# Second layer of a decoder: flips of four batches a slot later, wider steps for later batches, the last batch's norms together

## The diff under test

Cross-attention units of batches 1 to 4 in the second layer are flipped four slots after their scores and valued five slots after, and the output projection `yx` of these batches comes a slot later, with `after_x`, `sx` and `norm_x` behind it. From batch 3 to 6, `ya` comes two slots behind `ta` where it came one behind, and `after_a`, `sa`, `norm_a` and `xx` follow later. Of the last batch, `ta` comes two slots earlier and ahead of the other jobs of its slot, with `ya`, `after_a`, `sa` and `norm_a` close behind; `after_x` of batch 4 is put two slots further back. A buffer of `probs` is no longer the unit's number modulo four but the one given up first, and the waits on it follow. In TensorE's row the rule for values is kept: they come at the end of a slot that scores an "x" unit, at its beginning otherwise.

```diff
--- before.py
+++ after.py
@@ -46,6 +46,8 @@
 X_SCALE = XD ** -0.5
 FLIP_LAG = 3
 VALUE_LAG = 4
+
+LATER = range(1, 5)
 RING = 4
 PAIRED = (True, True)
 
@@ -80,6 +82,7 @@
         self.ring = nth % RING
         self.turn, self.side, self.side_nth = None, None, None
         self.bank, self.before = None, None
+        self.place, self.over, self.later = None, None, 0
 
 
 class Job:
@@ -137,10 +140,26 @@
             u.side = "s" if layer or u.kind == "a" else "v"
             u.side_nth = sides[u.side]
             sides[u.side] += 1
-            slots[u.nth + FLIP_LAG].flipped = u
-            slots[u.nth + VALUE_LAG].valued = u
+            u.later = int(layer == 1 and u.batch in LATER)
+            slots[u.nth + FLIP_LAG + u.later].flipped = u
+            slots[u.nth + VALUE_LAG + u.later].valued = u
     lay_scores(layer, units, slots)
+    lay_probs(units)
     return units, slots
+
+
+def lay_probs(units):
+
+    last = {i: None for i in range(RING)}
+
+    def given_up(i):
+        u = last[i]
+        return -1 if u is None else u.nth + (FLIP_LAG + u.later if u.turn is not None else 1)
+
+    for u in units:
+        u.place = min(last, key=given_up)
+        u.over = last[u.place]
+        last[u.place] = u
 
 
 def lay_scores(layer, units, slots):
@@ -212,20 +231,32 @@
             free = at(1)
             put(jobs, free, "va", k)
             out = last + 3
+
+            wide, final = 3 <= k < BATCHES - 1, k == BATCHES - 1
+            if final:
+                out = last + 1
             put(jobs, out, "ta", k)
-            put(jobs, out + 1, "ya", k)
-            put(pool, out + 2, "after_a", k)
-            put(stats, out + (3 if k < BATCHES - 1 else 2), "sa", k)
-            put(pool, out + (4 if k < BATCHES - 1 else 2), "norm_a", k)
-        put(jobs, min(out + 5, slot_of(layer, "x", k, 0) - 1), "xx", k)
+            put(jobs, out + (2 if wide else 1), "ya", k)
+            put(pool, out + (3 if wide else 1 if final else 2), "after_a", k)
+            put(stats, out + (5 if wide else 2 if final else 3), "sa", k)
+            put(pool, out + (6 if wide else 2 if final else 4), "norm_a", k)
+        put(jobs, min(out + (8 if layer and wide else 5), slot_of(layer, "x", k, 0) - 1), "xx", k)
         end = slot_of(layer, "x", k, 3) + VALUE_LAG + 1
+        if layer and k in LATER:
+            end += 1
         put(jobs, end, "yx", k)
-        put(pool, end + 1, "after_x", k)
+
+        behind = int(layer == 1 and k == LATER[-1])
+        put(pool, end + 1 + 2 * behind, "after_x", k)
         if layer:
             put(stats, end, "sz", k)
             if k < BATCHES - 1:
-                put(stats, end + 2, "sx", k)
-                put(pool, end + 3, "norm_x", k)
+                space = 1 if k in LATER else 0
+                put(stats, end + 2 + space + 2 * behind, "sx", k)
+                put(pool, end + 3 + space + behind, "norm_x", k)
+    for row in jobs.values():
+        if layer:
+            row.sort(key=lambda what: what not in (("ta", BATCHES - 1), ("ya", BATCHES - 1)))
     return jobs, stats, pool
 
 
@@ -522,7 +553,7 @@
                 before = FLIPS[layer][u.turn - len(banks)]
                 pe.wait_ge(flip_out_sem(s, before), before.side_nth + 1)
             for i in range(GROUP):
-                last = nc.tensor.transpose(banks[u.turn % len(banks)][0:keys, i * P:(i + 1) * P], probs[:, u.ring, i, 0:keys], ident)
+                last = nc.tensor.transpose(banks[u.turn % len(banks)][0:keys, i * P:(i + 1) * P], probs[:, u.place, i, 0:keys], ident)
             last.then_inc(s["flipped"], 1)
 
         def value_bank(layer, u):
@@ -813,10 +844,12 @@
 
             keys, scores = keys_of(layer, u), scores_of(layer, u)
             act.wait_ge(s["maxed"], u.nth + 1)
-            if u.nth >= RING and flips(layer, UNITS[layer][u.nth - RING]):
-                act.wait_ge(s["flipped"], UNITS[layer][u.nth - RING].turn + 1)
+            if u.over and flips(layer, u.over):
+                act.wait_ge(s["flipped"], u.over.turn + 1)
+            elif u.over:
+                act.wait_ge(s["summed_a"], u.over.own + 1)
             for i in range(GROUP):
-                last = nc.scalar.activation(probs[:, u.ring, i, 0:keys], scores[:, i, :], ACT.Exp, bias=negmax[:, u.ring, i:i + 1])
+                last = nc.scalar.activation(probs[:, u.place, i, 0:keys], scores[:, i, :], ACT.Exp, bias=negmax[:, u.ring, i:i + 1])
             last.then_inc(s["probs"], 1)
 
         def act_unit_flip_out(act, layer, s, u):
@@ -968,15 +1001,15 @@
         def dve_unit_inverse(dve, layer, s, u):
 
             dve.wait_ge(s["probs"], u.nth + 1)
-            nc.vector.tensor_reduce(xsum[:, u.ring, :], probs[:, u.ring, :, 0:keys_of(layer, u)], axis=AX_X, op=ALU.add)\
+            nc.vector.tensor_reduce(xsum[:, u.place, :], probs[:, u.place, :, 0:keys_of(layer, u)], axis=AX_X, op=ALU.add)\
                 .then_inc(s["summed"], 1)
             dve.wait_ge(s["summed"], u.own + 1)
-            nc.vector.reciprocal(xinv[:, u.ring, :], xsum[:, u.ring, :]).then_inc(s["inverted"], 1)
+            nc.vector.reciprocal(xinv[:, u.place, :], xsum[:, u.place, :]).then_inc(s["inverted"], 1)
 
         def dve_unit_sum(dve, layer, s, u):
 
             dve.wait_ge(s["probs"], u.nth + 1)
-            nc.vector.tensor_reduce(sums_a[:, u.group * GROUP:(u.group + 1) * GROUP], probs[:, u.ring, :, :], axis=AX_X, op=ALU.add)\
+            nc.vector.tensor_reduce(sums_a[:, u.group * GROUP:(u.group + 1) * GROUP], probs[:, u.place, :, :], axis=AX_X, op=ALU.add)\
                 .then_inc(s["summed_a"], 1)
 
         def dve_own_values(dve, layer, s, k):
@@ -1360,9 +1393,9 @@
 
         def gp_scale_probs(gp, layer, s, u):
 
-            part = probs[:, u.ring, :, 0:keys_of(layer, u)]
+            part = probs[:, u.place, :, 0:keys_of(layer, u)]
             hold(gp, s["inverted"], u.own + 1)
-            gp.tensor_tensor(part, part, xinv[:, u.ring, :].unsqueeze(2).to_broadcast([P, GROUP, keys_of(layer, u)]), ALU.mult)\
+            gp.tensor_tensor(part, part, xinv[:, u.place, :].unsqueeze(2).to_broadcast([P, GROUP, keys_of(layer, u)]), ALU.mult)\
                 .then_inc(s["scaled"], 1)
 
         def gp_after_a(gp, layer, s, k):
```

## What the kernel has to compute

```python
def _L1_attn_ref(x, w_in, b_in, w_out, b_out):
    x_proj = (x @ w_in.T + b_in).reshape(b, l, h, -1)
    q, k, v = jnp.split(x_proj, 3, axis=-1)
    att = jax.nn.softmax(jnp.einsum('blhd,bmhd->blmh', q, k) * scale, axis=2)
    opt = jnp.einsum('blmh,blhd->blhd', att, v).reshape(b, l, d)
    return opt @ w_out.T + b_out

def _L1_xattn_ref(x, context, Wq, Wkv, Wo, g_in, g_out, null_kv):
    x = stable_layernorm(x, g_in)
    q = x @ Wq
    k, v = jnp.split(context @ Wkv, 2, axis=-1)
    ...   # null key and value put in front
    attn = jax.nn.softmax(jnp.einsum('bhid,bhjd->bhij', q * SCALE, k), axis=-1)
    out = jnp.einsum('bhij,bhjd->bhid', attn, v)
    return stable_layernorm(out.transpose(0, 2, 1, 3).reshape(b, n, HEADS * DIM_HEAD) @ Wo, g_out)
...
x = _layernorm(x + _L1_attn_ref(x, ...), axis=-1)
x = _layernorm(x + _L1_xattn_ref(x, ctx_1024, ...), axis=-1)
```

## The kernel as it stood

| | |
|---|---|
| median of 3 runs | 585.85 us |
| profiled execution, its own time | 593.29 us |
| its span | 591.5 us |
| TensorE busy | 498.6 us (84%) |
| VectorE, ScalarE, GpSimd busy | 301.0, 289.6, 207.4 us |
| mean granted clock of TensorE | 0.876 |
| stretch 410 to 420 us: TensorE busy, clock | 8.32 of 10 us, 0.77 |
| stretch 420 to 430 us | 6.70 of 10 us, 0.91 |
| stretch 430 to 440 us | 9.89 of 10 us, 0.58 |
| stretch 470 to 480 us | 6.16 of 10 us, 0.63 |

### One profiled run, no edit

The page is one execution under the profiler, slowest core; times in us unless marked ns, Lnnn a source line. Parts: engine busy times, 40 slices in busy tenths (PEclk is TensorE's granted clock), DMA queues, the critical chain, the costliest instruction groups (busy, mean ns, idle before and its releaser), DMA issues.

```text
span 591.5 us, 10548 instructions
## 1 busy us (share of the span) xinstructions
PE 498.6 (84%) x3348; PEld 359.9 (61%) x3348; DVE 301.0 (51%) x873; ACT 289.6 (49%) x947; POOL 207.4 (35%) x384
## 2 busy tenths in 40 slices
PE   4999889999999998898886659798687788689993
PEld 4765454777877675745845547576565556456662
DVE  1334334656656765311317648646656633367882
ACT  1545445667766743254153428655555634223330
POOL 2000011324323543150062135546455645543543
PEclk9799999999999999779995658866967857879997
DMA  8900000000000000021412000000000000000000
GB/s 316 374 5 1 1 2 0 2 2 1 2 1 1 2 2 1 1 73 42 130 54 101 21 0 3 1 0 1 3 0 1 2 1 1 0 1 10 9 6 12
DMA packets 12210, 17.55 MB, mean 30 GB/s; under 512 B 897, under 2 KB 9729, under 8 KB 11777
## 3 DMA queue, kind: packets, MB, share of 16 engines
q1 hardware_dynamic: 11650, 15.89, 7.8%
q0 software_dynamic: 512, 1.05, 0.6%
HBM read 14.58 MB, written 2.36 MB: 29 GB/s over the span
## 4 chain that ended last, share of the span: by engine, by line
PE 59%; DVE 12%; ACT 10%; issue 9%; POOL 7%; DMA 1%; DVEq 0%; POOLq 0%; SPq 0%; ACTq 0%
PE bank L455 50%; PE bank L525 6%; ACT probs L819 5%; ACT k_a L865 2%; DVE negmax L958 2%; POOL rstd L1328 1%; POOL z L1341 1%; DMA attn_sb<-attn 1%; PE bank L639 1%; ACT mixt_x L834 1%; POOL ve L1327 1%; DVE r_sum L1255 1%; POOL z L1400 1%; POOL r L1338 1%; PE bank L614 1%
## 5 line engine op out<-in xcount | busy, mean ns | idle before, releaser
L819 ACT ACTIVATE probs<-bank,negmax 128x128 f32<-128x128 f32 (+2 forms) x512 | 136.6, 359 | 71.2 <-DVE negmax L958 71.0
L958 DVE TENSOR_REDUCE negmax<-bank 128x4 f32<-128x512 f32 (+2 forms) x128 | 73.4, 580 | 60.3 <-PE bank L455 60.0
L1365 POOL TENSOR_TENSOR probs<-probs,xinv 128x308 f32<-128x308 f32 (+1 forms) x64 | 45.0, 705 | 110.8 <-DVE xinv L974 110.8
L525 PE MATMUL bank<-const_sb,probs 128*128 128x128 f32 (+2 forms) x384 | 66.2, 299 | 11.4 <-POOL probs L1365 10.6
L455 PE MATMUL bank<-xt_a,attn_sb 128*128 128x128 f32 x384 | 62.2, 320 | 7.7 <-ACT xt_a L852 3.8
L455 PEld LDWEIGHTS bank<-xt_a,attn_sb 128*128 128x128 f32 x384 | 58.2, 233 | 11.6 <-issue 5.2
L525 PEld LDWEIGHTS bank<-const_sb,probs 128*128 128x128 f32 (+2 forms) x384 | 44.6, 143 | 32.3 <-POOL probs L1365 13.5
L826 ACT COPY probs_t<-bank 128x512 f32<-128x512 f32 (+1 forms) x64 | 37.8, 590 | 47.1 <-PE bank L525 47.0
L455 PE MATMUL bank<-g_x,xt_x 128*128 128x308 f32 (+1 forms) x128 | 54.1, 509 | 1.6 <-ACT xt_x L856 1.3
L455 PE MATMUL bank<-probs_t,v_x 77*64 77x128 f32 (+1 forms) x512 | 46.5, 308 | 4.3 <-DVE probs_t L965 1.6
L455 PE MATMUL bank<-ctx_all,ffn_sb 128*128 128x308 f32 x128 | 44.4, 466 | 6.8 <-ACT k_a L865 2.1
(11 more groups left out here) (184 smaller groups left out, 743.1 us busy)
## 6 DMA issues: line engine op xcount, KB each, us to landing
cross_sb<-cross SPq DMA_DIRECT2D x2, 2113.5 KB, 13.7
w_sb<-w SPq DMA_DIRECT2D x16, 256.0 KB, 4.9
ffn_sb<-ffn SPq DMA_DIRECT2D x1, 1672.0 KB, 7.0
attn_sb<-attn SPq DMA_DIRECT2D x2, 512.0 KB, 5.7
attn_sb<-attn SPq DMA_DIRECT2D x1, 772.0 KB, 17.9
slots_dram<-hidden SPq DMA_DIRECT2D x1, 640.0 KB, 18.7
outs_dram<-slot_out SPq DMA_DIRECT2D x2, 320.0 KB, 3.7
out<-cur_x SPq DMA_DIRECT2D x8, 64.0 KB, 1.5
```

The lines of the kernel that those rows point to most:

```text
L525: last = nc.tensor.transpose(banks[u.turn % len(banks)][0:keys, i * P:(i + 1) * P], probs[:, u.ring, i, 0:keys], ident)
L819: last = nc.scalar.activation(probs[:, u.ring, i, 0:keys], scores[:, i, :], ACT.Exp, bias=negmax[:, u.ring, i:i + 1])
L958: nc.vector.tensor_reduce(negmax[:, u.ring, :], scores_of(layer, u), axis=AX_X, op=ALU.max, negate=True)\
L1365: gp.tensor_tensor(part, part, xinv[:, u.ring, :].unsqueeze(2).to_broadcast([P, GROUP, keys_of(layer, u)]), ALU.mult)\
```

## Measured

Run time went up by 1.9%.

The changed kernel takes 600.21 us (median of 4 runs, 595.46 to 600.55) beside 586.64 us of the kernel before on the same chip: ratio 1.0194, 95% interval 1.0154 to 1.0234. It is slower by about 11 us by this ratio, and by 13.6 us between the two medians. Ratios here are estimated from the single runs, without those of a slower state that some executions fall into, and so are not the quotients of the medians.

A forecast was written before the change was run, and what follows sets the result against it. TensorE is busiest in the second layer's attention, so only its waits and the clock following them can move. Gains 1 + 4 + 5 + 1 less 2 give 9 us: 577 us from 585.85, range 566 to 588 (8 in 10).

The forecast's parts named there:

- Self-attention's output product (`ya`) two slots behind its transposition (`ta`) saves 4 us: Second layer's attention: TensorE's wait of 1.03 us for `mixt_a` goes in four periods, 4 us saved.
- The wait behind the projection moves to `cur_a` and doesn't go: After cross-attention's output projection: in three of four periods the 2.23 us wait stays, moving to the transposition of `cur_a`.
- The gain of 1 us in the first period: Only the first of the four periods loses its wait behind the cross-attention output projection, about 1 us.
- The projection's wait shrinks by 5 us: Cross-attention's output projection: its wait shrinks by about 1.2 us in four periods, 5 us.
- The new wait of values for their copies costs 2 us: Values directly following their flips need the copy between them: about 0.5 us a period, 2 us lost.
- The last batch's early norms gain 1 us: Last batch: norms two slots earlier remove the 2.57 us `cur_x` wait, but delay the scaling; counted as 1 us.
- The other side: Last batch's GpSimd norms hold TensorE 8 us, copies add 1 us per flip: 594 us; slower by over 1%, chance 0.12.
- The low-clock stretches stay: Second layer's attention: 2 to 3 us of idle stays in one piece, so low-clock stretches stay; no term in the sum.

The follow-up runs named there:

- the later flips alone: Kernel before with only flips, values and output projections of batches 1 to 4 in the second layer put later; 602.99 us beside 588.18 us.
- the wide steps added to the later flips: Changed kernel with the last batch's ta, ya and norms in their old slots and after_x of batch 4 not put back; 594.22 us, ratio 1.0119.
- the early norms and no delay: Changed kernel with after_x, sx and norm_x of batch 4 not put back; 591.52 us (ratio 1.0070), again 590.52 us (1.0058).
- the delay alone: Kernel before with the new choice of probs buffers and only after_x, sx and norm_x of batch 4 put back; 591.53 us, ratio 1.0069.
- the early norms beside it: Changed kernel with only the last batch's part and after_x of batch 4 two slots back, flips and ya as before; 596.59 us, ratio 1.0131.

## Looking back

### Why the prediction was wrong

The prediction was 577 us (566 to 588), faster than the 585.85 us of before. Measured are 600.21 us, and 599.55 us in a second series: slower by 1.9% (1.5 to 2.3%) and by 1.4% (0.5 to 2.3%).

**The main cause.** The change takes away about 11 us of TensorE's waits in the attention stage of the second layer (from the first transposition of `cur_x` to the first transposition behind the last output projection) and puts about 16 us of others in their place. In two traces of each kernel TensorE's idle time in this stage is 29.4 and 29.3 us before and 34.5 and 35.8 us after. That is 5 to 6.5 us of the loss of 10 to 14 us between the medians. Most of the rest is the same work at a lower clock: TensorE's busy time in the stage, for the same matmuls, was 134.0 and 129.6 us before and is 134.1 and 136.0 us after, at a granted clock of 0.76 and 0.78 before against 0.75 and 0.74 after. The first trace before is of an execution 7 us longer than the median, the second of one at the median; against the second, busy time grew by 4.5 and 6.4 us, and idle and busy time together by 9.7 and 12.9 us. So idle and clock have about equal parts. The new waits are shown; why the clock is lower is not.

In the waits of one trace each, the gains are: scaled probabilities 11.1 to 6.9 us, `mixt_a` (the copy that self-attention's output projection needs) 4.2 us to none, `cur_x` (an input of cross-attention) inside the stage 3.0 to 0.6 us. The losses are: copies of flips 2.3 to 9.6 us, `cur_a` (the next input of self-attention) 0.4 to 4.5 us, `mix_a` 0.4 to 2.4 us, `xt_x` 0.2 to 2.7 us, `mixt_x` (the copy that cross-attention's output projection needs) 5.8 to 6.3 us.

Three steps of the prediction failed: the price of values waiting for the copy of their flip (2 us, measured 7.3 us), the shorter waits in front of the output projections (5 us, measured none), and the clock, which the sum put at nothing. Point by point:

- **Self-attention's output product (`ya`) two slots behind its transposition (`ta`) saves 4 us: the waits went, the saving didn't come.** The waits for `mixt_a` (4.2 to 4.7 us) are gone. But this needed no wide steps: with the later flips alone they were 0.9 us already. With the wide steps added to the later flips, idle time of the stage did not fall (35.8, then 37.1 us, one trace each).
- **The wait behind the projection moves to `cur_a` and doesn't go: right.** GpSimd still has the norm of the projection in front of the scaling and of `cur_a`; in one period the wait before was 2.23 us for probabilities and is now 2.14 us for `cur_a`. The gain of 1 us in the first period did not come: 1.41 us for a copy and 1.22 us for `cur_a` took the place of 1.12 us.
- **The projection's wait shrinks by 5 us: wrong.** In front of the four projections of batches 1 to 4, TensorE waited 5.3 and 5.0 us for `mixt_x` in the two traces before, and 5.7 and 5.6 us after. I took the slot gained on TensorE for slack. But the copy to `mixt_x` stands on ScalarE behind long work in both kernels: at one projection behind the exponentials of a unit and the copies to `k_a` before (0.98 and 1.16 us), behind the copies to `k_a` and the exponentials of the next unit after (1.14 and 1.16 us).
- **The new wait of values for their copies costs 2 us: the term most mis-sized.** It grew by 7.3 us, to 9.6 us in 13 places. I counted only the copy itself. Its place on ScalarE is what costs: in one period the flip ended at 431.03, the copy began at 431.90 behind the exponentials of an "a" unit (1.14 us), and the values began at 432.55. With the later flips taken out of the changed kernel this wait was 1.8 us.
- **The last batch's early norms gain 1 us: not refuted; the gain depends on the other parts.** From the projection of batch 3 on, TensorE is idle for 16.7 and 17.3 us where before it was 14.5 and 12.3 us. But with the later flips and wide steps and without this part it was 18.0 us; with the early norms and no delay it was 16.1 and 16.0 us, and the time went from 594.22 to 591.52 and 590.52 us. Without the later flips the early norms lose: with the delay alone idle there was 16.3 us, with the early norms beside it 20.9 us. In the changed kernel the early `ta` waits 2.40 us for VectorE's weights, and behind `ta` in TensorE's row stands the projection of batch 4. GpSimd is idle for 7.86 us in that time, and then has all norms in one piece. Three rows of GpSimd's timeline in the changed kernel:

```profile
477.19 0.23 POOL L1360 TENSOR_SCALAR ve<-mv_a 128x1 f32<-128x1 f32 x1 [7.86 <-DVE mv_a L1032]
...
483.99 0.34 POOL L1371 TENSOR_SCALAR r<-mv_z,rinv_z 128x1 f32<-128x1 f32 x1
...
488.41 1.37 POOL L1398 TENSOR_TENSOR probs<-probs,xinv 128x312 f32<-128x312 f32 x2
```

  The statistics for the norm that starts at 483.99 were there at 474.57 (VectorE's `mv_z`), but it stood behind the two norms of the last batch. With this delay alone on the kernel before, the time was 591.53 us (1.0069, interval 1.0038 to 1.0101), idle between the projections of batches 4 and 5 being 9.2 us in place of 5.4 to 5.8.
- **The other side, a slower kernel by GpSimd's row of norms (8 us) and copies behind exponentials (1 us at each of 16 flips), at 594 us: the mechanism came, the sum was off.** These terms, less half the gains (5.5 us), come to about 604 us and not 594. Measured were three waits for probabilities behind the norms (1.05, 2.53 and 1.87 us), 7.3 us more for copies, and 600.21 us.
- **The low-clock stretches stay: they stayed and cost more.** The sum had no term for the clock. The clock was lower in the changed kernel's stage, in both traces.

What the parts do to each other was missed as a whole. Later flips alone took 602.99 us; the changed kernel without the later flips took 603.85 us; later flips with wide steps 594.22 us; these with the last batch's early norms, but without the delay, 591.52 and 590.52 us. The best set of them is still slower than before (ratios 1.0070 and 1.0058, both intervals above 1), with 33.9 and 35.0 us of idle time in the stage. Part of these differences is clock: for the same matmuls, TensorE's busy time in the stage was 134.9 us with the later flips alone, 125.5 us with the wide steps added, and 124.5 and 124.9 us with the early norms too.

**What stays open.** Taking the delay out of the changed kernel gives back 8 to 10 us between medians (4 to 8 us by the ratios), but idle time falls by only about 1 us. In the stretch ahead of the delayed norm, where all four engines have the same order in both, the changed kernel took 99.67 and 100.84 us at a clock of 0.77, the one without the delay 92.13 and 93.71 us at 0.83 and 0.84, with idle times of 17.8 and 18.4 against 17.8 and 19.0 us. This came twice for each program, and the mean granted clock of the runs agrees (0.872 to 0.882 in 8 runs, 0.880 to 0.899 in 20); why two programs with the same order there get different clocks was not found. Hence of what the delay seems to cost only the part behind that place, 2.7 to 4.7 us, can be put down to it by these traces, and of that only 0.7 to 1.3 us is idle time. The Trainium skill, page TensorE: Matmul & The Clock Gate, section "What's actually happening", says that the monitor behind the clock runs freely and is not reset when a kernel starts, so that the place where the clock changes varies. The traces of the kernel before (133.96 and 129.55 us busy for the same work) agree with this; no run here shows why each program nevertheless kept its share of low clock.

### What to carry to other kernels

When a step of a software pipeline moves by a slot, count on every engine what stands in front of it in its new place, not only the engine that waited. A wait taken from the busiest engine by moving its consumer returns where a copy or a norm on an in-order engine stands behind something longer. Before such a change is judged, take the idle time of the whole stage (length less busy time) from two traces: here it repeated within 1.3 us, while the length of the stage moved by 4.5 us with the clock; within parts of the stage idle time moved by 2.2 us. Take the clock beside it: what looked like a gain of 9 us from the wide steps was busy time at a higher clock, with no less idle. And don't put a ready piece of work behind one that isn't ready, in the queue of an engine that feeds others.

### What the runs showed that was not expected

Two programs with the same order of instructions had different shares of low clock, in both traces of each. The same 16 matmuls took 2.08 us at the lower level (1.2 GHz, granted 0.50) and 1.16 us at the higher (2.4 GHz, granted 1.00), and how long the lower level lasted decided whether a period took about 23 or 20 us. In one period TensorE waited 1.41, 1.22 and 0.24 us ahead of that product, in the changed kernel and in the one without the delay alike. In both the clock fell to 0.50 at the same place, behind the wait of 1.22 us: the score product that follows took 1.38 us in each. In the kernel without the delay it was back at 1.00 after about 3 us, in the changed kernel after about 10 us. So the waits did not tell the two apart; the length of the low stretch did.
